# An attention block and two local-attention layers on eight cores: sums jobs moved behind their pieces, and a product moved from GpSimd to VectorE

### What does this kernel compute?

```python
# per core: x is (2048, 1024)
# 1. global attention, 16 heads of 64, rotary positions
q, k = rope(split(x @ wq + bq), split(x @ wk + bk)); v = split(x @ wv + bv)
x = layernorm(x + softmax(q k^T / 8) v @ wo + bo)
y = x
# 2. two layers
for l in range(2):
    q, k, v = split(shift_token(y) @ wqkv[l])            # 8 heads of 64
    q, k = xpos(l2norm(q) * qs, l2norm(k) * ks)
    y = y + local_attention(q, k, v, window=512) @ wo[l]  # own and previous window
    a, g = split((ln(shift_token(y)) * lg + lb) @ w1[l] + b1)
    y = y + (a * gelu(g)) @ w2[l] + b2
out = layernorm(x + y)
```

### What does the change do?

In the pairs an "s" job stands two jobs behind its piece, with four buffers of squares, not two. The planner opens no K, Q, s or V job in a step with scores until some steps after the last job in the same bank has ended; what is then behind is made up with up to three matmuls a step. In the layers VectorE multiplies a chunk's output by the reciprocals, one or two steps after the chunk's last values, in the place of GpSimd; `sums_used` waits for whichever engine did chunk n.

```diff
-PAIR_JOBS = [("K", 0), ("K", 1), ("s", 4), ("K", 2), ("s", 5), ("K", 3), ("s", 6), ("Q", 0), ("s", 7), ("Q", 1), ("s", 0),
-             ("Q", 2), ("s", 1), ("Q", 3), ("s", 2), ("s", 3)]
+PAIR_JOBS = [("K", 0), ("K", 1), ("K", 2), ("s", 4), ("K", 3), ("s", 5), ("Q", 0), ("s", 6), ("Q", 1), ("s", 7),
+             ("Q", 2), ("s", 0), ("Q", 3), ("s", 1), ("s", 2), ("s", 3)]
...
+        self.left = {}
...
-                job = self.queue.pop(i)[1]
+                job = self.queue[i][1]
+                if job[0] in "KQsV" and qk is not None and self.left.get(self.bank(job), -2) + 1 > now:
+
+                    break
+                self.queue.pop(i)
...
             self.ended[self.jobs[g]] = now
+            self.left[self.banks[g]] = now + (2 if self.jobs[g][0] in "KQ" else 1)
...
-                        want = min(total, -(-total * (s + 1) // 56))
-                        self.step(want - given, qk=u)
-                        given = want
+                        want = min(total, -(-total * (s + 1) // 54))
+                        self.step(min(3, want - given), qk=u)
+                        given = total - self.mm_left()
...
-        m.SQ = [at(179 + i, 512, BF16) for i in range(2)]
+        m.SQ = [at(k, 512, BF16) for k in (179, 180, 205, 206)]
...
+        def sums_used(e, n):
+
+            if n < 32:
+                e.wait_ge(s.P_ot, n + 1)
+            else:
+                e.wait_ge(s.V_ot, n - 31)
...
# gpsimd_program, K and Q pieces
-                        if r >= 2:
-                            k0, _, p0, c0 = rope_job[r - 2]
+                        if r >= 4:
+                            k0, _, p0, c0 = rope_job[r - 4]
...
-                        e.tensor_tensor(m.SQ[r % 2], dst, dst, ALU.mult).then_inc(s.P_sq, sq.up())
+                        e.tensor_tensor(m.SQ[r % 4], dst, dst, ALU.mult).then_inc(s.P_sq, sq.up())
...
# gpsimd_program, products: of the pairs alone
-                for n in (UNITS[u][0] for u in st.av if UNITS[u][3]):
-                    wait = 6 if CHUNKS[n][0] == "g" and n < 31 else 1
+                for n in (UNITS[u][0] for u in st.av if UNITS[u][3] and CHUNKS[UNITS[u][0]][0] == "g"):
+                    wait = 6 if n < 31 else 1
...
-                        oa, ob = m.oT[a % 2][b][0:64, :], m.oT[a % 2][b][64:128, :]
-                        if a >= 2:
-                            job_done(e, "o", l, 4 * a - 5, 1)
-                        e.wait_ge(s.S_rc, n - 32 + 1)
...
# tensor_job, o
-                    e.wait_ge(s.P_ot, lchunk[(l, a // 4, LP - 1)] + 1)
+                    sums_used(e, lchunk[(l, a // 4, LP - 1)])
...
# vector_program, at the start of a step
+                for n in outs.pop(now, []):
+                    kind, l, a, b = CHUNKS[n]
+                    if a >= 2:
+                        job_done(e, "o", l, 4 * a - 5, 1)
+                    e.wait_ge(s.S_rc, n - 31)
+                    e.tensor_tensor(m.oT[a % 2][b][0:64, :], m.RA[n % 2][0:64, :], m.R[n % 2][0:64, :], ALU.mult)
+                    e.tensor_tensor(m.oT[a % 2][b][64:128, :], m.RB[n % 2][64:128, :], m.R[n % 2][64:128, :],
+                                    ALU.mult).then_inc(s.V_ot, 1)
...
                     e.tensor_copy(m.RAB[n % 2], bank(4, 2)).then_inc(s.V_oe, 1)
+                    if CHUNKS[n][0] == "l":
+                        outs.setdefault(now + (1 if CHUNKS[n][2:] == (NW - 1, LP - 1) else 2), []).append(n)
```

More of the change, by code:

```diff
@@ L606, in build_nc @@
               "S_xt", "S_exp", "S_pj", "S_sq", "S_ri", "S_rc", "S_rs", "S_gg", "S_own", "S_gel", "S_xb",
-              "V_cst", "V_xc", "V_pj", "V_ra", "V_rb", "V_ta", "V_kq", "V_oe", "V_rs", "V_rc", "V_own", "V_g", "V_mv", "V_ln",
+              "V_cst", "V_xc", "V_pj", "V_ra", "V_rb", "V_ta", "V_kq", "V_oe", "V_rs", "V_rc", "V_ot", "V_own", "V_g", "V_mv", "V_ln",
               "V_x0", "V_lb", "V_h2", "V_w2",
@@ L752, in sync_layer @@
                         e.dma_start(out=m.XR[(t - 1) % 4], in_=src[(t + 3) * 128:(t + 4) * 128, :]).then_inc(D_xr[(t - 1) % 4], 16)
-            e.wait_ge(s.P_ot, 48 + 16 * l)
+            sums_used(e, 47 + 16 * l)
             e.dma_start(out=m.B2, in_=dins[f"l{l}_b2"]).then_inc(s.D_b2, 16)
@@ L850, in gpsimd_program @@
                     kind, l, a, b = CHUNKS[n]
[L851 to L854, removed]
-                        oa, ob = m.oT[a % 2][b][0:64, :], m.oT[a % 2][b][64:128, :]
-                        if a >= 2:
-                            job_done(e, "o", l, 4 * a - 5, 1)
-                        e.wait_ge(s.S_rc, n - 32 + 1)
+                    oa, ob = m.OT[a][0:64, b * 512:(b + 1) * 512], m.OT[a][64:128, b * 512:(b + 1) * 512]
+                    e.wait_ge(s.V_rc, 4 * (n + 1))
                     if h == 0:
@@ L1093, in tensor_job @@
                 e.wait_ge(s.P_sq, r + 1)
-                k = e.matmul(out, ones2, m.SQ[r % 2], start=True, stop=True)
+                k = e.matmul(out, ones2, m.SQ[r % 4], start=True, stop=True)
             elif kind == "W":
@@ L1182, in vector_program @@
             mtile = [0, 0]
-            sums, recips = {}, {}
+            sums, recips, outs = {}, {}, {}
             e.memset(tiny, 1e-30).then_inc(s.V_cst, 1)
@@ L1196, in vector_program @@
                     if n >= 2:
-                        e.wait_ge(s.P_ot, n - 1)
+                        sums_used(e, n - 2)
                     e.tensor_copy(m.RAB[n % 2], bank(4, 2)).then_inc(s.V_oe, 1)
+                    if CHUNKS[n][0] == "l":
+                        outs.setdefault(now + (1 if CHUNKS[n][2:] == (NW - 1, LP - 1) else 2), []).append(n)
                 if st.qk == 0:
```

### What does the profiler show before the change?

How to read it: one execution, slowest core, us unless ns; L and a number is a source line. 1 busy time by engine, 2 the same in 40 slices (tenths; PEclk the granted TensorE clock), 3 DMA queues, 4 the chain that set the end, 5 groups by cost and what they waited for, 6 DMA issues and landing times.

```text
span 2447.0 us, 33911 instructions; the slowest of 8 cores (2434.1 to 2447.0 us)
## 1 busy us (share of the span) xinstructions
PE 2120.8 (87%) x10384; PEld 860.3 (35%) x10384; DVE 1117.7 (46%) x1727; ACT 1113.4 (46%) x1308; POOL 750.0 (31%) x592
## 2 busy tenths in 40 slices
PE   5888889889987668777699999998777689999998
PEld 2322222222222233333244444443333334444443
DVE  4454555566555566555622222113566552222355
ACT  1377778889875315666422211223666722211100
POOL 3132333333343256543111001224743302000343
PEclk9999999999999879898899999999999899999999
DMA  8100002300011251124445121433122427321243
GB/s 219 28 1 9 10 1 44 56 15 1 18 44 70 69 162 46 57 83 113 146 81 92 35 44 35 145 106 121 18 95 78 130 96 129 61 35 26 95 167 126
DMA packets 51643, 177.70 MB, mean 73 GB/s; under 512 B 6672, under 2 KB 7056, under 8 KB 49040
## 3 DMA queue, kind: packets, MB, share of 16 engines
q1 hardware_dynamic: 36352, 124.15, 14.5%
q0 software_dynamic: 15120, 51.39, 12.3%
HBM read 184.95 MB, written 41.95 MB: 93 GB/s over the span
## 4 chain that ended last, share of the span: by engine, by line
PE 71%; DVE 10%; issue 7%; DMA 4%; POOL 3%; ACT 3%; DVEq 0%; SPq 0%; POOLq 0%; ACTq 0%
PE PS L1160 24%; PE PS L1175 12%; PE PS L1044 8%; PE PS L986 6%; PE PS L1089 5%; PE PS L1128 3%; PE PS L1079 2%; DMA spill_x<-ARENA 2%; PE PS L1100 2%; PE PS L1124 2%; DMA ARENA<-x 2%; PE PS L1134 2%; PE PS L1056 1%; DVE ARENA L1354 1%; PE PS L995 1%
## 5 line engine op out<-in xcount | busy, mean ns | idle before, releaser
L1429 ACT ACTIVATE ARENA<-PS,gbias 128x1024 bf16<-128x1024 f32 x512 | 553.8, 1116 | 151.6 <-PE PS L987 147.0
L1160 PE MATMUL PS<-ARENA 128*128 128x512 bf16 x2816 | 613.3, 381 | 0.0
L1160 PEld LDWEIGHTS PS<-ARENA 128*128 128x128 bf16 x2816 | 276.2, 98 | 333.3 <-issue 5.2
L1253 DVE SCALAR_TENSOR_TENSOR ARENA<-PS,b_s,ARENA 128x512 bf16<-128x512 f32 x176 | 132.0, 750 | 456.2 <-ACT ARENA L1496 456.0
L1496 ACT ACTIVATE ARENA<-PS,b_s 128x512 f32<-128x512 f32 x176 | 120.9, 688 | 463.3 <-PE PS L1160 463.3
L1044 PE MATMUL PS<-ARENA 128*128 128x512 bf16 x1024 | 313.9, 394 | 8.7 <-ACT ARENA L1429 4.0
L1175 PE MATMUL PS<-ARENA 128*128 128x512 bf16 x1408 | 306.5, 379 | 4.2 <-DVE ARENA L1253 4.2
L986 PE MATMUL PS<-ARENA 64*128 64x512 bf16 x512 | 202.6, 396 | 20.3 <-ACT ARENA L1429 16.8
L987 PE MATMUL PS<-ARENA 64*128 64x512 bf16 x512 | 203.5, 398 | 0.0
L817 POOL TENSOR_TENSOR ARENA<-ARENA 128x512 bf16<-128x512 f32 x64 | 82.0, 1282 | 392.6 <-DVE ARENA L1356 392.6
L1175 PEld LDWEIGHTS PS<-ARENA 128*128 128x128 bf16 x1408 | 137.1, 98 | 167.5 <-issue 5.2
(11 more groups left out here) (118 smaller groups left out, 2648.9 us busy)
## 6 DMA issues: line engine op xcount, KB each, us to landing
ARENA<-spill_x SPq DMA_DIRECT2D x80, 512.0 KB, 3.9
spill_x<-ARENA SPq DMA_DIRECT2D x64, 512.0 KB, 2.8
ARENA<-l_w POOLq DMA_DIRECT2D x44, 512.0 KB, 5.2
ARENA<-x SPq DMA_DIRECT2D x32, 512.0 KB, 5.1
ARENA<-l_w POOLq DMA_DIRECT2D x44, 256.0 KB, 8.4
ARENA<-xpos SPq DMA_DIRECT2D x8, 1024.0 KB, 7.4
ARENA<-spill_x SPq DMA_DIRECT2D x32, 256.0 KB, 2.9
out<-ARENA SPq DMA_DIRECT2D x16, 512.0 KB, 2.6
```

What stands on the lines that cost most here:

```text
L1160: k = e.matmul(bank(2 * p + ag), m.W1[cc % 4][:, c * 256 + ag * 128:c * 256 + ag * 128 + 128], m.XW[b][:, c, :], start=c == 0, stop=c == 7)
L1253: e.scalar_tensor_tensor(m.H2[b][cc], bank(2 * mlp_pair(i)[0]), b1c[:, cc:cc + 1], m.GL[j % 3], ALU.add, ALU.mult).then_inc(s.V_h2, 1)
L1429: e.activation(exps(u), bank(2 * (u % 2), 2), AF.Exp, bias=gbias[a % 2][:, b:b + 1], scale=GSCALE).then_inc(s.S_exp, 1)
```

### How fast was the old version?

| | before |
|---|---|
| median of 3 runs | 2448.26 us (2447.6 to 2450.47) |
| the profiled execution, its own time | 2448.51 us |
| its span on the slowest core (core 3) | 2447.0 us |
| TensorE matmul busy | 2120.8 us (87%) |
| VectorE busy | 1117.7 us (46%) |
| ScalarE busy | 1113.4 us (46%) |
| GpSimd busy | 750.0 us (31%) |
| chain that ended last | TensorE 71%, VectorE 10%, GpSimd 3%, ScalarE 3% |

### Faster or slower?

The kernel now needs 1.1% less time.

The changed kernel takes 2420.4 and 2423.7 us against 2447.6 to 2450.5 us: 0.9891 of the time before, 95% interval 0.9862 to 0.992, or about 27 us less. In half of its executions the cores of one die ran at a lower granted clock; every time and ratio here leaves such executions out, of all kernels.

A forecast was written before the change was run, and what follows sets the result against it. In the attention TensorE and ScalarE were nearly equal limits; in the layers TensorE waited for GpSimd's product and VectorE's evictions. 2448 - 20 (attention) - 16 (layers) = 2412 us, between 2388 and 2438 us 8 times in 10.

The forecast's parts named there:

- 20 us in the attention: Attention: up to 48 us of TensorE's waits go, uneven steps give back a little more than half, net gain 20 us.
- 16 in the two layers: Layers: some 26 us of TensorE's wait for GpSimd's product go, 10 us more waits for VectorE come, net 16 us.
- first limit: Attention: TensorE and ScalarE limit nearly equally; TensorE stalls mainly on the reordered jobs, and its stalls also starve ScalarE.
- both waits nearly go: Attention: TensorE's 26.6 us for GpSimd's squares and 21.4 us for VectorE's bank reads nearly go, 48 us at most.
- it gives back a little more than half: Attention: the bank rule's empty and full steps make smooth work uneven, costing a little more than half of the 48 us.
- The credit that I gave to the moved sums jobs: Attention: 26.6 us of waits for squares, read as the last sums job right behind the last piece, should nearly go.
- both terms of the sum: Layers: some 26 us of waits for GpSimd's second product go; 10 us more waits for VectorE's evictions come.
- the second term: Layers: VectorE takes up 64 halves, at most 48 us, adding 10 us to TensorE's waits for its evictions.

### Why was the prediction right, and where its steps failed?

The forecast was 2412 us, 36 us less than before: 20 us in the attention and 16 in the two layers. Measured were 2420.4 and 2423.7 us, about 27 us less, of which the attention gives 21 and the layers 4 to 6.

The main cause of the measured gain is the rule that keeps a job out of a bank until some steps after the last job there has ended. With the rule and its catching up (up to three matmuls a step, the jobs spread over 54 steps and not 56) the kernel took 0.9918 of the time before, and its attention 724.5 us, against 723.9 for the whole change and 744.9 before. The new rate without the rule took 782.0 us in the attention. With the new order of the sums jobs and four buffers alone the kernel took 2449.7 us and its attention 744.5 us: no gain.

**The attention, 20 us forecast, 21 measured: right in its first limit, and in size partly by luck.** TensorE was to be freed of waits in its own queue, and it was: on core 3 it was idle for 102.0 us before and 82.8 after, at nearly the same busy time. One of the waits in the kernel before, between a sums job and the next piece, by TensorE's rows in time order (start us, us, and in brackets the idle time before and what ended it; L1089 is a piece, L1094 a sums job, L1044 values, L986 and L987 scores):

```profile
144.92 0.39 PE L1089 MATMUL PS<-ARENA 128*128 128x512 bf16 x1
145.15 0.38 PE L1094 MATMUL PS<-ARENA,ones_s 128*128 128x512 bf16 x1
145.37 0.59 PE L1044 MATMUL PS<-ARENA 128*128 128x512 bf16 x2
145.89 0.39 PE L986 MATMUL PS<-ARENA 64*128 64x512 bf16 x1
145.90 0.39 PE L987 MATMUL PS<-ARENA 64*128 64x512 bf16 x1
147.25 0.59 PE L1089 MATMUL PS<-ARENA 128*128 128x512 bf16 x2 [0.96 <-DVE ARENA L1354]
```

A piece ends at 145.3, one sums job goes to the other bank, and the next piece is back in the first bank, which VectorE still reads; scores that could run stand behind it. In the kernel with the rule and its catching up alone TensorE runs two more steps of scores and values in that place, and the piece (L1095) then comes with three matmuls a step:

```profile
144.75 0.38 PE L1100 MATMUL PS<-ARENA,ones_s 128*128 128x512 bf16 x1
...
145.81 0.60 PE L1050 MATMUL PS<-ARENA 128*128 128x512 bf16 x2
146.35 0.39 PE L992 MATMUL PS<-ARENA 64*128 64x512 bf16 x1
...
146.67 0.60 PE L1050 MATMUL PS<-ARENA 128*128 128x512 bf16 x2
147.24 0.37 PE L992 MATMUL PS<-ARENA 64*128 64x512 bf16 x1
...
147.58 0.81 PE L1095 MATMUL PS<-ARENA 128*128 128x512 bf16 x3
```

**The step "both waits nearly go" failed.** Of the 21.4 us for bank reads and 26.6 us for squares, the first fell to 5.8 and the second only to 15.7 us: one wait a pair is left, of 2.1 to 2.3 us, though the last sums job now stands three steps behind the last piece and not one. All 18 bank waits lay in the first three pairs of heads, most of whose steps carry two matmuls of jobs and not one: there six pieces a pair start one step behind the last piece in their bank, in the later pairs two steps. The gain lies there too: these pairs take 93.0, 87.0 and 86.7 us for 99.4, 94.8 and 95.0. The next three pairs take 1 to 2 us more each than before, and the one after them 4 us less, for a reason told at the end.

**The step "it gives back a little more than half" held as a share, not in us.** The forecast was that 48 us of waits go and 28 come back. By the trace 26.5 us went, and the waits for ScalarE's exponentials grew by 15.8 us. A part is the uneven steps (18 waits of at most 1.1 us). Another is a 2.4 us wait at the end of a pair: ScalarE stands in order behind the guard of the next pair (VectorE's bound for its softmax), which comes from the last sums. So fewer waits went and fewer came, and the two terms together leave only 10.7 us. The rest of the 19.2 us of idle time was in no term of the sum: 3.5 us in which the values waited for VectorE's copy-out, 2.2 us of the projection behind the last pair (22.5 to 20.3 us), and 2.6 us in gaps too short for the list of waits. That these fill up the 20 us is luck.

**The credit that I gave to the moved sums jobs was wrong.** With order and buffers alone the wait for squares fell from 26.6 to 15.8 us, and the bank waits rose from 21.4 to 32.0. TensorE takes its work in order here, so a wait that is taken away uncovers the next one.

**The layers, 16 us forecast, 4 to 6 measured: both terms of the sum were mis-sized, and a third was left out.** The forecast took away 26 us of TensorE's waits for GpSimd's product and put in 10 us of waits for VectorE. With the layer part alone the kernel took 0.9974 of the time before, some 6 us less, and in the trace of the whole change the layers took 4 us less. The K and Q pieces and the projection in the kernel before, by the groups by line (busy us, mean ns, idle before, its releasers):

```profile
L1128 PE MATMUL PS<-ARENA 128*128 128x512 bf16 x512 | 136.3, 402 | 22.5 <-DVE ARENA L1334 12.0 <-DVE ARENA L1382 7.2 <-DVE ARENA L1388 2.0
...
L1134 PE MATMUL PS<-ARENA 128*128 128x512 bf16 x256 | 75.8, 427 | 51.5 <-POOL ARENA L867 36.5 <-DVE ARENA L1388 6.1 <-DVE ARENA L1334 5.4
```

The wait for the product fell from 36.5 to 14.1 us on core 3, by 22.4 and not 26. What is left of it are the two ends of a layer's attention, 6.9 and 7.3 us: there copy, other work of ScalarE, two logarithms, exponential and product follow each other and no job fills the place. The projection's other waits, nearly all for VectorE, rose from 15.0 to 21.8 us, and those of the K and Q pieces from 22.5 to 29.3: 13.6 us where 10 were taken. And the scores' waits for ScalarE, which the sum did not have, rose from 8.3 to 11.5 us. With these numbers 16 us shrink to about 6. That VectorE's added work is behind the second term, as the prediction said, shows when most of it is left out: with products cut to 64 of 512 columns the changed kernel took 2411.2 us in one execution, 9 to 13 less, and the projection's other waits went back to 15.2 us (median over the cores; 15.3 before). Of the 8.5 us that the pieces' waits had gained only 3.1 went, so that part stays open.

### What carries over to other kernels?

Alternating between two banks does not keep them apart when jobs differ in length: a job of one matmul between two of eight brings the long ones back to back in one bank. Let the planner ask when a bank was last used, and fill the gap with work that is ready; but judge it together with the rate at which jobs are given out, because the same jobs over 54 steps and not 56, without that rule, cost 1.5%. When an in-order queue loses one wait, look at what stands next in it before the saving is counted.

### What did the runs show of the hardware that was not expected?

Before the change pair 6 took 85.3 us and the three pairs ahead of it 80.2 to 80.7 us, though its jobs are the same. At its end VectorE's guard (the bound for the next pair's softmax, a few elements) meets four GpSimd additions of 128 by 1024 f32. First pair 6, then pair 3, by VectorE's rows in time order:

```profile
702.61 0.17 DVE L1228 COPY gsw<-gprod 64x4 f32<-64x4 f32 x1
702.81 2.30 DVE L1229 COPY gsw<-gprod 64x4 f32<-64x4 f32 x1
705.21 2.19 DVE L1231 TENSOR_TENSOR gc<-gprod,gsw 128x4 f32<-128x4 f32 x1
```

```profile
461.70 0.17 DVE L1228 COPY gsw<-gprod 64x4 f32<-64x4 f32 x1
461.89 0.17 DVE L1229 COPY gsw<-gprod 64x4 f32<-64x4 f32 x1
462.16 0.16 DVE L1231 TENSOR_TENSOR gc<-gprod,gsw 128x4 f32<-128x4 f32 x1
```

The additions run from 702.75 us for 9.23 us, 2.3 us each, and a copy of 0.17 us takes one of them whole. ScalarE waits for that guard, and TensorE 4.7 us for ScalarE. In the changed kernel the part of the guard that ScalarE waits for is done before the additions come and pair 6 takes 81.0 us, so by the traces 4 of the 21 us in the attention are this meeting avoided; it was not tried by itself. A smaller one is added: at the ends of pairs 3 to 6 two operations of the guard on 128 by 4 elements now take 1.30 and 1.04 us beside GpSimd's products of 64 by 512, where the first took 0.93 to 1.15 and the second 0.16 in pairs 3 to 5 before. With GpSimd at rest the two take 0.23 and 0.16 us, ahead of pair 0. The Trainium skill, "SBUF — State Buffer", section "Who interferes with whom", says that such a copy, or an operation with two SBUF inputs, can meet GpSimd at a shared port and that the loser blocks for the whole instruction; the 2.30 and 2.19 us beside 2.3 us agree.

What follows a stall of TensorE can be slower too. At the end of pair 0 in the kernel before, TensorE stood still for 4.19 us up to 189.49 us; stretches of 4 us there (length; busy us and instructions of PE, PEld, DVE, ACT, POOL; granted clock; DMA share; GB/s):

```profile
186.00:190.00 4.00, 0.51 (x2) 0.34 (x3) 2.21 (x3) 0.52 (x1) 2.95 (x3) 0.91 0.00 0
190.00:194.00 4.00, 4.00 (x15) 0.68 (x13) 2.45 (x7) 2.02 (x4) 2.42 (x3) 0.67 0.00 0
194.00:198.00 4.00, 3.26 (x16) 0.84 (x14) 0.00 (x0) 4.00 (x5) 0.00 (x0) 1.00 0.82 131
```

The granted clock is a mean over the two levels of 2.4 and 1.2 GHz; for part of the second stretch it was at the lower one, and two matmuls of the values took 1.06 us at 189.87 us and 0.60 us at 192.81. So a wait taken out of TensorE's queue can be worth more than its own length. A shorter wait need not spare that: in the changed kernel the wait at this place is 2.12 us, up to 185.32 us, and the granted clock is still 0.58 from 185 to 187 us and 0.57 from 187 to 189.
